# K and Q projected with the weights stationary and the tokens moving

**Trace summary.** One profiled execution on the slowest core, in us unless ns is written; L12 is line 12 of the kernel. 1 busy time (PEld: TensorE's weight loads), 2 busy tenths in 40 slices (PEclk: granted clock), 3 DMA queues, 4 the chain that ended last, 5 costly groups with the idle time before them and its releaser, 6 DMA issues.

```text
span 484.7 us, 9093 instructions
## 1 busy us (share of the span) xinstructions
PE 438.3 (90%) x3596; PEld 336.8 (69%) x3596; DVE 268.5 (55%) x523; ACT 170.7 (35%) x373; POOL 56.2 (12%) x98
## 2 busy tenths in 40 slices
PE   4877889999999999999977986599999999999997
PEld 4774657667676777776655655488888788888885
DVE  3664557868888887877778324334444342222223
ACT  2441115654555545454646433023333111111111
POOL 6001012111212122211212100000000000000000
PEclk9999659999999999999995998599999999999999
DMA  7467475574777677556377402483350013000002
GB/s 227 185 171 173 116 181 146 126 177 120 185 194 192 159 181 193 143 150 176 80 214 244 133 1 65 124 274 101 90 170 7 1 48 128 0 1 0 1 1 87
DMA packets 68394, 60.20 MB, mean 124 GB/s; under 512 B 7200, under 2 KB 56352, under 8 KB 66816
## 3 DMA queue, kind: packets, MB, share of 16 engines
q1 hardware_dynamic: 66304, 59.08, 44.7%
q0 software_dynamic: 2048, 0.54, 0.5%
HBM read 38.09 MB, written 20.97 MB: 122 GB/s over the span
## 4 chain that ended last, share of the span: by engine, by line
PE 74%; DVE 9%; issue 8%; DMA 6%; SPq 2%; ACT 1%; POOLq 0%; POOL 0%; DVEq 0%; ACTq 0%
PE PS L787 38%; PE PS L966 13%; PE PS L851 9%; PE PS L881 5%; DVE mx L656 3%; PE PS L936 2%; PE PS L862 2%; DMA Qst<-stack_scratch 2%; DMA stack_scratch<-kqL 1%; DMA fin<-in_WdT_dram 1%; PE PS L939 1%; DVE stats L628 1%; DMA stack_scratch<-kqH 1%; PE PS L953 1%; DMA bcol<-in_bv_dram 1%
## 5 line engine op out<-in xcount | busy, mean ns | idle before, releaser
L512 ACT ACTIVATE PT<-PS 128x512 f32<-128x512 f32 x128 | 69.5, 594 | 93.2 <-PE PS L862 93.2
L656 DVE TENSOR_REDUCE mx<-PS 128x4 f32<-128x512 f32 x128 | 82.4, 686 | 33.5 <-PE PS L851 32.2
L851 PEld LDWEIGHTS PS<-Kst,Qst 24*128 24x128 f32 x512 | 40.7, 196 | 48.3 <-issue 23.2
L851 PE MATMUL PS<-Kst,Qst 24*128 24x128 f32 x512 | 59.4, 312 | 15.9 <-DVE mx L656 8.4
L862 PE MATMUL PS<-Qst,Kst 26*128 26x128 f32 x512 | 57.7, 304 | 0.3
L467 POOL DMA_DIRECT2D Qst<-nmT x64 | 36.9, 580 | 167.2 <-ACT nmT L476 167.0
L639 DVE SCALAR_TENSOR_TENSOR hu<-th,PS 128x512 f32<-128x512 f32 (+1 forms) x22 | 15.1, 687 | 70.1 <-ACT th L497 70.1
L862 PEld LDWEIGHTS PS<-Qst,Kst 26*128 26x128 f32 x512 | 39.3, 189 | 2.6 <-issue 1.6
L881 PE MATMUL PS<-PT,Vpad 128*32 128x128 f32 x1024 | 39.6, 285 | 0.0
L497 ACT ACTIVATE th<-PS 128x512 f32<-128x512 f32 (+1 forms) x22 | 13.1, 597 | 75.2 <-PE PS L787 75.2
L966 PE MATMUL PS<-dH,hH 128*128 128x512 f32 (+1 forms) x88 | 35.4, 402 | 1.6 <-DVE x2L L615 1.6
(11 more groups left out here) (108 smaller groups left out, 773.4 us busy)
## 6 DMA issues: line engine op xcount, KB each, us to landing
stack_scratch<-kqH SPq DMA_DIRECT2D x32, 256.0 KB, 3.0
Kst<-stack_scratch SPq DMA_DIRECT2D x32, 192.0 KB
Qst<-stack_scratch SPq DMA_DIRECT2D x32, 192.0 KB
stack_scratch<-kqL SPq DMA_DIRECT2D x16, 256.0 KB, 3.3
fin<-in_WgT_dram SPq DMA_DIRECT2D x10, 256.0 KB, 3.4
fin<-in_WuT_dram SPq DMA_DIRECT2D x10, 256.0 KB, 3.7
fin<-in_WdT_dram SPq DMA_DIRECT2D x10, 256.0 KB, 4.3
xin<-in_x_dram SPq DMA_DIRECT2D x8, 256.0 KB, 6.3
```

The source lines that it names most:

```text
L512: act.activation(PT[e % PTN][:, k, :, :], PS[:, 2 + k, :].rearrange("p (c t) -> p c t", c=4), ACT.Exp, scale=DK ** -0.5).then_inc(exp_read ...
L656: dve.tensor_reduce(mx[:, 2 * k:2 * k + 2, 2 * i:2 * i + 2], PS[:, k, :].rearrange("p (m h t) -> p m h t", m=2, h=2), AX.X, ALU.max, negat ...
L851: last = pe.matmul(PS[:, bank, (2 * half + h) * S:(2 * half + h + 1) * S], Q[r0:r0 + RROWS, 2 * i + h, :], K[r0:r0 + RROWS, 2 * i + h, :], ...
```

**Old kernel.**

- median of 3 runs: 489.95 us (486.6 to 493.29)
- profiled execution, its own time: 486.51 us
- its span: 484.7 us
- TensorE matmul busy: 438.3 us, 90%
- TensorE weight load busy: 336.8 us, 69%
- VectorE busy: 268.5 us, 55%
- ScalarE busy: 170.7 us, 35%
- mean granted TensorE clock: 0.951

**Task.**

```python
def proj(x, W, bias):
    y = x @ W.T + bias                     # (8, 128, 512)
    y = y.reshape(b, s, H, dk, M)          # H = 16, dk = 8, M = 4
    return jnp.transpose(y, (0, 2, 1, 3, 4))
def interfere(x):
    return x + 0.1 * amp[0] * jnp.einsum('bhsdi,hij->bhsdj', x, interference)
qh, kh, vh = (interfere(proj(q, Wq, bq)), interfere(proj(k, Wk, bk)), interfere(proj(v, Wv, bv)))
scores = jnp.einsum('bhqdm,bhkdm->bhqkm', qh, kh) / math.sqrt(dk)
weights = jax.nn.softmax(scores, axis=3)
out = jnp.einsum('bhqkm,bhkdm->bhqdm', weights, vh)
out = jnp.transpose(out, (0, 2, 1, 3, 4)).reshape(b, s, dm)
x = x + (out @ Wo.T + bo)
x = x + ffn(layernorm(x))
```

**Change tried.** For K and Q, the weights become stationary, in blocks of 128 output columns (one member m), and the 128 tokens move. The result of a projection stands with the output columns on the partitions and the tokens along the row, four blocks of 128 tokens in one bank, each block an accumulation of its own. The bias becomes one column per m (`bT`), made once by four small matmuls from row 0 of the bias tile (the job "biasC"). `kq` holds the stack's layout straight away, the job "stack" has no work on TensorE and takes no bank, and the splits into `kqH` and `kqL` read `kq` in SBUF and not PSUM. The V projection is unchanged.

```diff
+                    if j[0] == "biasC":                      # VectorE
+                        multiplied(dve, *j)
+                        dve.tensor_copy(bT[j[1]][:, :], ps[:, 0:M]).then_inc(dve_done, 1)
...
                     if j[0] == "proj" and j[1] != VW:        # VectorE
                         multiplied(dve, *j)
                         if b == 0:
-                            ended(dve, "bias", j[1])
-                        dve.tensor_tensor(kq[:, :], ps, bias[j[1]][:, :], ALU.add).then_inc(dve_done, 1)
+                            ended(dve, "biasC", j[1])
+                        since(dve, dve_done, stacks_split[-1])
+                        dve.tensor_tensor(kq[:, :].rearrange("p (m t) -> p m t", m=M),
+                                          ps.rearrange("p (m t) -> p m t", m=M),
+                                          bT[j[1]][:, :].unsqueeze(2).broadcast_to([P, M, S]), ALU.add
+                                          ).then_inc(dve_done, 1)
...
                     if j[0] == "stack":                      # ScalarE
                         w = j[1]
-                        multiplied(act, *j)
+                        ended(act, "proj", w, b)
                         if b:
                             act.wait_ge(stack_written[w], 16 * PARTS * b)
-                        high(kqH[w][:, :, :], ps.rearrange("p (m t) -> p m t", m=M))
+                        high(kqH[w][:, :, :], kq[:, :].rearrange("p (m t) -> p m t", m=M))
...
                     if j[0] == "stack":                      # VectorE
                         w = j[1]
-                        low(j, kqL[w][:, :, :], ps.rearrange("p (m t) -> p m t", m=M), kqH[w][:, :, :]
+                        stacks_split.append(DONE[j])
+                        low(j, kqL[w][:, :, :], kq[:, :].rearrange("p (m t) -> p m t", m=M), kqH[w][:, :, :]
                             ).then_inc(dve_done, 1)
...
-                return product(ps, lambda p, i: X[p][:, i, :], lambda p, i: (WH, WL)[p][w][:, i, :], KB, part)
+                if w == VW:                                  # TensorE
+                    return product(ps, lambda p, i: X[p][:, i, :], lambda p, i: (WH, WL)[p][w][:, i, :], KB, part)
+
+                for m in range(M) if part is None else part:
+                    last = product(ps[:, m * S:m * S + S], lambda p, i: (WH, WL)[p][w][:, i, m * P:m * P + P],
+                                   lambda p, i: X[p][:, i, :], KB)
+                return last
...
-                    if j[0] == "stack":                      # TensorE
-                        w = j[1]
-                        ended(pe, "proj", w, b)
-                        for k in range(KB):
-                            last = pe.transpose(ps[:, k * S:k * S + S], kq[:, k * P:k * P + P], ident[:, :])
+                    if j[0] == "biasC":
+                        ended(pe, "bias", j[1])
+                        for m in range(M):
+                            last = pe.matmul(ps[:, m:m + 1], bias[j[1]][0:1, m * P:m * P + P], ident[0:1, 0:1],
+                                             start=True, stop=True)
```

More of the change, by code:

```diff
@@ L85, in plan @@
     W = lambda w: [("W", w, k) for k in range(KB)]
-    for job in (*W(KW), ("norm", 0), ("split_ctx", 0), ("bias", KW), ("xn", 0), ("proj", KW, 0), *W(QW), ("stack", KW, 0),
-                ("cin", 0), ("stack_load", KW, 0), ("xT", 0), ("xin", 0), ("bias", QW), ("proj", QW, 0), *W(VW)[:2],
+    for job in (*W(KW), ("norm", 0), ("split_ctx", 0), ("bias", KW), ("xn", 0), ("biasC", KW), ("proj", KW, 0), *W(QW), ("stack", KW, 0),
+                ("cin", 0), ("stack_load", KW, 0), ("xT", 0), ("xin", 0), ("bias", QW), ("biasC", QW), ("proj", QW, 0), *W(VW)[:2],
                 ("stack", QW, 0), ("stack_load", QW, 0)):
@@ L137, in build @@
     steps, at = plan()
-    NO_BANK = ("split_ctx", "norm", "xn", "resid", "stats2", "norm2", "Wo", "ffw", "ffw_load", "x2_load", "gate", "up",
+    NO_BANK = ("stack", "split_ctx", "norm", "xn", "resid", "stats2", "norm2", "Wo", "ffw", "ffw_load", "x2_load", "gate", "up",
                "half", "half_out", "stack_load", "xin", "cin", "xres", "x1", "x2")
@@ L155, in build @@
     DONE = {j: n + 1 for n, j in enumerate(
-        j for j in order if j[0] not in ("shift", "biasT", "norm_out") and j[:2] != ("proj", VW))}
+        j for j in every if (j in JOB or j[0] == "stack") and j[0] not in ("shift", "biasT", "norm_out")
+        and j[:2] != ("proj", VW))}
     with ExitStack() as ctx:
@@ L208, in build @@
         bias = [sb(f"bias{w}", [P, D]) for w in range(2)]
+        bT = [sb(f"bT{w}", [P, M]) for w in range(2)]
         bob = sb("bob", [P, D])
@@ L648, in gated @@
                                   ).then_inc(hL_ready, 1)
-            rec_used = [0]
+            rec_used, stacks_split = [0], [0]
             for g in steps:
```

**Predicted.** The prediction took TensorE to bound the attention from 85 to 240 us. From 490 us it added 34 for 16 projections, took off 3 for idle time and added 1 for the bias: 522, said as 521 us, between 500 and 548.

**Effect.** Run time went up by 14.4%.

The kernel became slower: 559.21 us (552.85 to 562.74) against 488.27 us, a ratio of 1.144 with a 95% interval of 1.128 to 1.161. That is 71 us more, where the forecast had 31 (521 against 490), and above the range.

What follows compares the result with a forecast made beforehand.

Steps and rivals of the forecast that it cites:

- TensorE bounds the attention: From 85 to 240 us TensorE is busy 24.43 of 25.00 us, so a microsecond added there is the kernel's.
- 2.1 us a projection: Each K or Q projection: 5.4 us new, less 2.8 old and 0.43 of transposes; 16 of them add 34 us.
- 0.112 us a step: Time of each new 128-column K or Q matmul, from float32 ones of that shape; 48 make 5.4 us.
- the transposes are worth 0.43 us a projection: The four transposes of a stack go, saving 0.43 us in each K or Q projection.
- The cheaper one: Rival: full-array matmuls take 0.058 us like the scores, a projection stays at 2.8 us, kernel 483 us.
- The dearer one: Rival: 0.17 us a step, as between score matmuls in a row group; projection 8.2 us, kernel about 565 us.
- the sum: Whole kernel: 490 + 34 - 3 + 1 = 522 us, given as 521 us.
- 3 us of it vanish in idle time before 85 us: Before 85 us, some of the added 34 us falls into TensorE's idle time, say 3 us.
- The 1 us for the bias column: Prologue: a short chain of a copy, four tiny matmuls and a copy, twice, costs about 1 us.

Runs made afterwards that it cites:

- the wide form: The changed kernel with K and Q projections issued again as 12 matmuls of 512 columns, tokens stationary, rest of the change kept: ratio 1.003, median 488.82 us.

**Why the prediction was right about the step and wrong about the time.**

**Main cause.** Two costs of the same size, both from the 128-column matmuls. In this kernel a matmul with a full stationary block does not start more often than its weights are loaded, and the load of 128 columns takes 0.11 us at full clock. A matmul of 512 columns (0.23 us) hides it; one of 128 columns does not. With the K and Q projections as float32 passes, which keep every load and every record but fill the step with moving columns, the kernel took 525.7 us (1.074 of the kernel before beside it); with 512-column matmuls and all the rest of the change in place it took 488.8 (1.003). The difference is (1.074 - 1.003) x 488 = 35 us, and that is the load. The changed kernel itself took 559.2 us (1.144), another 34 us, and that is the clock: with the F32R streams of 128 columns TensorE was at half clock for 140 us, with the float32 passes for 61, before for 47. That these streams lose the clock is shown; why they do is not (see below).

**Right, within a tenth: TensorE bounds the attention, so its added time is the kernel's.** The prediction added 2.1 us a projection and took it all as kernel time. VectorE and ScalarE were as busy after as before, and a batch with two such projections grew by 3.9 us at full clock. The Trainium skill, page "TensorE: Matmul & The Clock Gate", section "LDWEIGHTS (loading the stationary operand)", says that the load time follows the stationary columns, columns divided by 1.2 in ns; an estimate by that is 107 ns for 128 and 53 for 64. The trace agrees at full clock, with steps of 0.11 and, with 64 stationary columns, 0.06 us, though at 64 the moving columns may set the step as well; at half clock it measured 0.21 us.

**Right in size, by luck in its reason: 0.112 us a step.** The prediction read it off float32 matmuls of the same shape. But in those the moving columns alone would take the time: a float32 record of 512 columns took 0.43 us, four times 0.107, an F32R one 0.23 (float32, kernel after, eight records up to the next start at 62.76):

```profile
59.32 3.60 PE L941 MATMUL PS<-Wn,bvT 128*128 128x512 f32 x8
```

The F32R step has the same size for another cause. With half of the stationary columns loaded it fell to 0.06 us, and the kernel took 489.2 us. A row that shows the load nearly alone came with the change: the small bias matmuls move one column, and their eight loads of 128 columns, on one row, took 0.96 us, that is seven steps of 0.11 and the 0.19 us of one load (weight loads of TensorE, kernel after):

```profile
36.95 0.96 PEld L951 LDWEIGHTS PS<-ident,bias 1*128 1x128 f32 x8 [2.13 <-DVE bias L684]
37.92 0.19 PEld L797 LDWEIGHTS PS<-xTH,WH 128*128 128x128 f32 x1
```

**Right: the transposes are worth 0.43 us a projection.** With the wide form and no transposes a batch took 26.7 us and not 27.5 at full clock, 0.44 a projection. As kernel time the gain was not there: 1.003 (0.999 to 1.007). The profiled execution spent 65 us at half clock in place of 47, and that gave it back.

**Right: neither rival step was met.** The cheaper one was 0.058 us a step, from the scores, and 483 us. The scores load their 24 to 26 rows in four row groups that overlap; full-array matmuls got 0.06 us only with half the stationary columns. The dearer one was 0.17 us a step and 565 us. That the kernel came near 565 is chance: its steps were 0.11 us at full clock and 0.21 at half, and none was 0.17.

**Wrong: the sum was made at full clock.** The prediction took 16 projections of 2.1 us more and let 3 us of it vanish in idle time before 85 us. At full clock the term was nearly right (1.9, so 31 us). But nothing vanished early; the first batches lost most. Short matmuls in batches 0 to 2 alone cost 36 us (528.2 us in all), 6 each; in batches 3 to 7 alone 28 us (515.4 us), 2.8 each. The missing term is 34 us of clock: the sum gave the clock nothing. The rows hinted at it: the slices before had digits of 5 and 6 in this stretch, so the clock there was not safe, and the new stream was to run just there. The 1 us for the bias column was not measured by itself.

How the clock was lost, in the trace after. The first fall follows an idle time: near 37.9 us, after 2 us of it and the one-column matmuls, the Q projection starts at full clock. The starts widen within its first nine matmuls and stay wide for the other 39:

```profile
38.65 0.28 PE L797 MATMUL PS<-xTH,WH 128*128 128x128 f32 x1
38.76 0.38 PE L797 MATMUL PS<-xTL,WH 128*128 128x128 f32 x1
38.93 0.41 PE L797 MATMUL PS<-xTH,WL 128*128 128x128 f32 x1
...
47.25 0.41 PE L797 MATMUL PS<-xTH,WL 128*128 128x128 f32 x1
```

In those 8.5 us it never rose, and it was back only after 52 us, in float32 matmuls. The idle time comes with the bias column, and in the kernel with 512-column matmuls and the same bias column the clock fell there too, at 33.8 us, but was back at about 37.

The second fall has no idle time before it. From 56.44 to 69.46 us TensorE was busy for 12.96 of 13.02 us at a granted clock of 1.00. The short projection from 63.11 to 68.4 us and the eight score matmuls behind it ran at full clock, and then the starts were 0.21 us apart, the clock 0.50 from 69.5 to 72 us:

```profile
68.39 0.28 PE L797 MATMUL PS<-cH,WL 128*128 128x128 f32 x1
68.60 0.94 PE L867 MATMUL PS<-Kst,Qst 24*128 24x128 f32 x8
69.46 0.46 PE L797 MATMUL PS<-xTH,WH 128*128 128x128 f32 x1
69.72 0.42 PE L797 MATMUL PS<-xTL,WH 128*128 128x128 f32 x1
```

With short matmuls in batches 0 to 2 alone it fell in the middle of this projection:

```profile
70.44 0.28 PE L797 MATMUL PS<-xTH,WH 128*128 128x128 f32 x1
70.56 0.31 PE L797 MATMUL PS<-xTL,WH 128*128 128x128 f32 x1
70.67 0.41 PE L797 MATMUL PS<-xTH,WL 128*128 128x128 f32 x1
70.88 0.42 PE L797 MATMUL PS<-xTH,WH 128*128 128x128 f32 x1
```

With float32 passes in the same place it stood at 1.00 from 56 to 71 us. Nor did the short stream bring the clock back. In the kernel before, a projection of 512-column matmuls that began at half clock at 50.96 us was back at full clock by 55.7; in the run with float32 passes one that began at 76.72 was back by 80.1. The rows of the kernel before:

```profile
50.96 0.78 PE L787 MATMUL PS<-WH,xTH 128*128 128x512 f32 x1
...
55.37 0.47 PE L787 MATMUL PS<-WL,xTH 128*128 128x512 f32 x1
55.68 0.39 PE L787 MATMUL PS<-WH,xTL 128*128 128x512 f32 x1
```

And yet in batches 3 to 7 the same short F32R matmuls, with scores between, stayed at 1.00. The Trainium skill, page "TensorE: Matmul & The Clock Gate", section "Part 1: The HAM clock gate", says that activity releases the throttle and sets the clock by how busy TensorE has been. The busy share of the profile did not foretell it: from 90 to 95 us after the change it was 5.00 of 5.00 us at a clock of 0.50.

**Left open.** Why the short F32R stream loses the clock and does not bring it back. That its moving columns need only about half of each 0.11 us step fits the float32 passes, which fill the step and keep the clock. It does not fit the kernel with 64 stationary columns: there the moving columns filled the 0.107 us step at half clock, and 48 matmuls in 5.2 us still did not raise it. Nothing here separates the data type from the filling of the step. How the two halves split varies too: the kernel before with its 512-column matmuls cut into four of 128, tokens stationary, took 545.4 us with 105 us at half clock, at the same cost of 4.7 us a batch at full clock. It kept the clock until 65 us, without the idle time of the bias column. What lets the mixed stream of the late batches keep the clock was not isolated.

**What to carry to other kernels.**

Before cutting a matmul into shorter ones, compare the moving time of one with the load of its stationary columns: here the load of 128 stationary columns took 0.11 us, hidden behind 512 moving F32R columns and bare behind 128. Removing four transposes of 0.11 us does not pay for 36 more loads of the same size. Where the clock already falls below 1.00 in the stretch that is changed, add a term for it: a stream may look fully busy and still fall to half clock or stay there, and then every step, of other jobs too, takes about twice as long (0.21 and not 0.11 us, 0.43 and not 0.23).

**What the runs showed of the hardware that was not expected.**

- The same 48 records and loads per projection cost 34 us more in the kernel as F32R of 128 columns than as float32 passes, through the clock alone (mean 0.874 against 0.942), although TensorE counted as busy in both.
- In the changed kernel the clock fell from full to half at 69.4 us, after 13 us in which TensorE was busy for 12.96.
- With 64 stationary columns the 128 moving ones filled each step of 0.107 us, and the clock still stayed at half through a whole projection of 5.2 us.
- The weight load slows with the clock: steps of 0.11 us at full and 0.21 at half clock in the load-bound stream.
- The moving operand can be the weights or the tokens: the 128-column form cost 4.7 us a batch at full clock either way.
